# Moving the output weight's preparation out of the first batch's head and into its core

## The chip, the core and the metric

The kernel runs on one core of one Trainium2 chip. The metric is the device time of one execution in microseconds (us), as the median over several executions of the same program. All times below are in us unless they are marked ns.

Engines go by the names of the profile: PE is the matrix engine (PEld its weight load), DVE the vector engine, ACT the scalar engine, POOL the engine called `gpsimd` in the code, SP the one called `sync`, which here does nothing but issue DMAs. Each engine works through its own instructions strictly in order and waits on semaphores. A semaphore is a counter which other engines or DMAs raise.

## The reference

One transformer layer on four batches of 512 rows of width 512: a cross attention with 16 heads of width 128, whose keys and values come from two parts of a context (257 "image" rows, 255 "text" rows) with a projection of their own each, and a ternary feed-forward part. Cut to what matters here:

```python
def attention(x, context):
    img, txt = context[:, :257], context[:, 257:]
    q     = rms_norm(x @ q_w + q_b, nq_s)                 # 512 -> 2048, 16 heads of 128
    k_txt = rms_norm(txt @ k_w + k_b, nkt_s);  v_txt = txt @ v_w + v_b
    k_img = rms_norm(img @ ki_w + ki_b, nki_s); v_img = img @ vi_w + vi_b
    out = sdpa(q, k_txt, v_txt) + sdpa(q, k_img, v_img)   # two softmaxes, one per part
    return out @ o_w + o_b                                # o_w: 2048 x 512

x = x + attention(layernorm(x), ctx)
x = x + ffn(layernorm(x))                                 # ternary w1, w3, w2
```

The biases `v_b` and `vi_b` are carried through `o_w` once for all rows: `o_b + (v_b + vi_b) @ o_w` is one row that is added to every output row.

## The kernel before

The matmuls run on float16 pairs. Every float32 operand is split into a high and a low part, and each product is made of three matmuls (the helper `triple`). The six weights `WQ, WK, WKI, WV, WVI, WO` are cut into four chunks each, of 128 x 2048 numbers (1 MB). In the first batch each chunk is prepared once: it is loaded raw into a "unit" (`load_raw`, `UNIT_OF`), its mean square is summed (on ACT by `square_sum`, or for `WV` and `WVI` as a product of the chunk with itself on PE, `chunk_products`, whose diagonal DVE sums in `gram_diagonals`), that sum is added over the partitions by POOL (`statistics`, a `partition_all_reduce`), DVE makes a power-of-two scale of it (`weight_scales`), ACT writes the high part (`split_high`), DVE the low part (`split_low`), and SP stores the pair to DRAM (`store_split`). Later batches load the pairs back (`load`, `load_half`).

The batches run one after the other, each with a `head(b)` (the projections q and k, tile by tile, `j` from 0 to 15 for q and then again for k) and a `core(b)` (76 slots `s`; 64 of them start one 128-row unit of attention: scores, softmax, transposed probabilities by DMA, probabilities times values, and between them the jobs "v", values, and "o", output projection). All engines walk through the slots in the same written order with fixed lags: in slot `s` PE makes the scores of unit `s`, DVE the maxima of unit `s-1`, POOL negates these, ACT takes the exponentials, DVE the reciprocals of unit `s-2` and the low probabilities of unit `s-4`. The scores rotate through three PSUM banks, and the score matmul of unit `n` waits until the maxima of unit `n-3` are read. After the fourth batch comes the feed-forward part.

In the kernel before, the whole preparation of all six weights lies in `head(0)`. The chunks of `WO` come among those of `WV` and `WVI`, through three places: the two halves of `pt` (places 4 and 5) and `xt` (place 6). PE also makes the four bias rows (`bias_row`, eight small matmuls each, into banks 4, 4, 3 and 2) at the end of `head(0)` and in slot 0 of `core(0)`; DVE adds them up in `ob_row`, and `bias_spread` spreads the row over the partitions. ACT's `core(0)` begins only when every chunk is split:

```python
act.wait_ge(s_wlo, len(SPLITS))
```

POOL's work in a core slot is three `tensor_scalar` instructions and nothing else; after the last unit it runs

```python
pool.wait_ge(s_reh, b + 1)
pool.partition_all_reduce(warm[:, :], tiny[:, :], P, RMAX).then_inc(s_reh, 1)
context_max(b + 1)
```

that is, one all-reduce whose result nobody uses, and then one on the next context's maximum. Lines that the prediction names: L857 `affine_select` on POOL, L869 `statistics`, L875 POOL's cast of a q or k tile in the head, L914 POOL's negated maxima, L920 and L924 POOL's two other core instructions, L928 the all-reduce above, L976 `square_sum`, L983 `split_high`, L1168 exponentials, L1348 to L1352 `weight_scales`, L1377 `first_low` (a low part made by halves), L1387 `split_low`, L1698 DVE's bias row, L1755 maxima, L1771 low probabilities, L2124 PE's bias row.

Of the kernel before, what the change touches and what calls it, by code (L numbers as in the profile page):

```python
# [14 lines left out]
ALU = mybir.AluOpType  # L15
# [16 lines left out]
NC = 4  # L32
# [22 lines left out]
def build(nc, x, ctx_in, q_w, q_b, k_w, k_b, v_w, v_b, ki_w, ki_b, vi_w, vi_b, o_w, o_b,  # L55
          nq_s, nkt_s, nki_s, w1, w2, w3, out):
    ctx = ExitStack()
    with ctx:
# [307 lines left out]
        def wait(eng, s, value):  # L366

            if value > 0:
# [7 lines left out]
                  (WO, 0, 4), (WO, 1, 5), (WV, 0, 0), (WVI, 0, 1), (WO, 2, 6), (WO, 3, 4), (WV, 1, 2), (WVI, 1, 3)]  # L376
# [6 lines left out]
        for c_ in range(2):  # L383
# [4 lines left out]
                       [(WKI, 2), (WKI, 3)], [(WV, 3), (WVI, 3)], [(WV, 2), (WVI, 2)], [(WO, 0), (WO, 1)],  # L388
                       [(WV, 0), (WVI, 0)], [(WO, 2), (WO, 3)], [(WV, 1), (WVI, 1)]]
        G_Q01, G_Q23, G_K, G_KI01, G_KI23, G_V3, G_V2, G_O01, G_V0, G_O23, G_V1 = range(11)  # L390
        GROUP_OF = {e: g for g, es in enumerate(STAT_GROUPS) for e in es}

        def group_cols(g):
# [7 lines left out]
                   (WV, 2): 3, (WVI, 2): 0, (WV, 3): 6, (WVI, 3): 7, (WO, 0): 1, (WO, 1): 2,  # L401
                   (WV, 0): 4, (WVI, 0): 3, (WO, 2): 5, (WO, 3): 0, (WV, 1): 1, (WVI, 1): 2}
# [29 lines left out]
        def split_wait(eng, w, c):  # L432
# [10 lines left out]
            if (w, c) == (WO, 3):  # L443
                eng.wait_ge(s_obm, 1)
            if (w, c) == (WO, 2):
                eng.wait_ge(s_vl, L_ORDER.index(2) + 1)
            if (w, c) == (WO, 0):
                eng.wait_ge(s_vl, L_ORDER.index(3) + 1)
# [77 lines left out]
        ROW_BANKS = [bank[4], bank[4], bank[3], bank[2]]  # L526
        spread_bank = bank[3]
        ROW_SLOT, SPREAD_SLOT = 1, 6
# [37 lines left out]
        def _(sp):  # L566
# [44 lines left out]
            def first_head():  # L611
# [21 lines left out]
                load_raw(WO, 0)  # L633
                store_split(6)
                store_split(7)
                load_raw(WO, 1)
                store_split(8)
                store_split(9)
                load_raw(WV, 0)
                store_split(10)  # L640
                store_split(11)
                load_raw(WVI, 0)
                store_split(12)
                store_split(13)
                load_raw(WO, 2)
                store_split(14)
                load_raw(WO, 3)
                store_split(15)
                load_raw(WV, 1)
                store_split(16)  # L650
                load_raw(WVI, 1)
                store_split(17)
                store_split(18)
                store_split(19)
                sp.dma_start(xres[:, :, :], x_view[0]).then_inc(s_xres, 16)
                for n in range(20, 24):
                    store_split(n)
                for t in (4, 5, 6):
                    sp.wait_ge(s_wst[t], 16 * [e[2] for e in SPLITS].count(t))
# [78 lines left out]
            def weights(b, u):  # L738
# [28 lines left out]
            def core(b):  # L767

                for u in range(NU):
# [78 lines left out]
        def _(pool):  # L848
# [28 lines left out]
            def head(b):  # L877
# [14 lines left out]
                for j in range(H):  # L892
# [5 lines left out]
                    if b == 0 and j == 7:  # L898
                        statistics(G_O01)
                    if b == 0 and j == 12:  # L900
                        statistics(G_V0)
                    if b == 0 and j == 13:
                        statistics(G_O23)
                    if b == 0 and j == 15:
                        statistics(G_V1)

            def core(b):

                for s in range(NU + LAG_REC):
# [7 lines left out]
                    if 0 <= u < NU:  # L917
# [41 lines left out]
        def _(act):  # L959
# [10 lines left out]
            def square_sum(w, c):  # L970
# [5 lines left out]
                act.activation(halves(junk.rearrange("p a n -> p (a n)")), chunk, ACT.Square, scale=2.0 ** -20,  # L976
# [77 lines left out]
            def head(b):  # L1054
# [33 lines left out]
                for j in range(H):  # L1088
# [5 lines left out]
                    if b == 0 and j == 12:  # L1094
                        square_sum(WO, 2)
                        square_sum(WO, 3)
# [1167 lines left out]
```

## Time and profile before

| | us |
|---|---|
| median of 3 runs | 1244.68 |
| lowest and highest | 1244.09 and 1247.98 |
| profiled execution, its own time | 1244.37 |
| span of that execution, first to last instruction | 1242.5 |
| busy: PE, DVE, ACT, POOL | 1177.9, 1079.8, 883.9, 465.9 |

The span is what the views divide; 1.9 us of the execution's own time lie outside it. Busy shares are averages over stages with different limits, so each stage is read by itself. In the first batch, `head(0)` ends near 165 us after the span's start, `core(0)` runs from there to about 318, and the head of the second batch starts near 350.

### The profile page before, as it was taken

To read this page: it belongs to the slowest core of one execution; us is meant where nothing else is said; L and a number is where in the kernel's file an instruction comes from. 1 tells how busy PE (TensorE), PEld (TensorE's weight loads), DVE (VectorE), ACT (ScalarE), POOL (GpSimd) and SP (SyncE) were. 2 spreads that over 40 slices of the span, in tenths; PEclk is the share of its full clock that TensorE was granted. 3 is DMA by queue.
4 is the path that set the end of the run, shared out by engine and by line. 5 is a ranking of instruction groups with operands and counts; after the bars stand their busy time and mean duration, and the time that the engine had idled before them with its cause. 6 is when DMAs were issued, how large, how long until landed. Compare 5 with 4: busy or idle time off the path is not lost.

```text
span 1242.5 us, 21297 instructions
## 1 busy us (share of the span) xinstructions
PE 1177.9 (95%) x6279; PEld 610.0 (49%) x6279; DVE 1079.8 (87%) x3041; ACT 883.9 (71%) x2009; POOL 465.9 (37%) x963
## 2 busy tenths in 40 slices
PE   4997789999999999999999999999999999999998
PEld 2475444434447744444458544444486443444443
DVE  6899879999978699999867799999596999978885
ACT  6989837877377678775487578773865887746774
POOL 1323214555234245553143255550341555542330
PEclk9998899999999999999999999999999999999999
DMA  9958947998795869997959599979875899796454
GB/s 347 397 206 308 368 179 174 183 225 162 174 303 166 286 172 213 194 194 153 288 170 296 164 215 187 212 149 231 261 206 214 211 193 199 153 266 158 104 114 98
DMA packets 404828, 263.82 MB, mean 212 GB/s; under 512 B 348229, under 2 KB 365253, under 8 KB 393450
## 3 DMA queue, kind: packets, MB, share of 16 engines
q1 hardware_dynamic: 404416, 262.36, 80.3%
q8 instruction: 51, 0.84, 0.3%
q14 instruction: 63, 0.52, 0.1%
q10 hardware_dynamic: 298, 0.11, 0.0%
HBM read 138.91 MB, written 36.86 MB: 141 GB/s over the span
## 4 chain that ended last, share of the span: by engine, by line
PE 49%; DVE 16%; issue 12%; ACT 6%; POOL 3%; DMA 1%; SPq 0%; DVEq 0%; ACTq 0%
PE psum L1941 13%; PE psum L1943 13%; PE psum L1942 13%; DVE ring L1771 6%; PE psum L2213 5%; ACT ring L1168 5%; POOL snmax L914 3%; DVE ring L1755 3%; PE psum L2223 3%; DVE xres L1725 1%; DVE smax L1755 1%; DVE vt L1688 1%; DVE qt L1789 1%; DVE kt L1307 0%; PE psum L2063 0%
## 5 line engine op out<-in xcount | busy, mean ns | idle before, releaser
L1168 ACT ACTIVATE ring<-ring,snmax 128x257 f32<-128x257 f32 (+1 forms) x512 | 254.7, 500 | 121.6 <-POOL snmax L914 121.3
L1941 PE MATMUL psum<-xc,ws 128*128 128x255 f16 (+2 forms) x768 | 239.5, 312 | 13.9 <-DVE ws L1387 7.2
L1942 PE MATMUL psum<-xc,ws 128*128 128x255 f16 (+2 forms) x768 | 239.5, 312 | 0.0
L1943 PE MATMUL psum<-xc,ws 128*128 128x255 f16 (+2 forms) x768 | 239.4, 312 | 0.0
L1755 DVE CUSTOM_DVE_ANT_0 ring<-psum,rob,rq 128x257 f32<-128x257 f32 (+1 forms) x512 | 224.9, 477 | 2.7 <-PE psum L1943 2.7
L1771 DVE SCALAR_TENSOR_TENSOR ring<-ring,srp 128x257 f16<-128x257 f32 (+1 forms) x512 | 222.7, 479 | 0.3 <-ACT ring L1177 0.3
L914 POOL TENSOR_SCALAR snmax<-smax 128x2 f32<-128x2 f32 x256 | 85.5, 334 | 270.4 <-DVE smax L1755 270.4
L924 POOL TENSOR_SCALAR ring<-ring,srec 128x255 f16<-128x255 f32 x256 | 141.4, 552 | 24.3
L1177 ACT ACTIVATE ring<-ring,srp 128x257 f16<-128x257 f32 x256 | 127.8, 499 | 1.5 <-POOL srp L920 1.5
L875 POOL CAST kt<-ring 128x512 f16<-128x512 f32 x64 | 70.4, 1109 | 118.1 <-ACT ring L1041 118.1
L1941 PE MATMUL psum<-pt,vt 128*128 128x512 f16 x256 | 97.0, 379 | 9.2 <-DMA pt<-ring 8.1
L1941 PEld LDWEIGHTS psum<-xc,ws 128*128 128x128 f16 x768 | 76.5, 100 | 55.0 <-DVE ws L1387 11.8
L1941 PE MATMUL psum<-kt,qt 128*128 128x512 f16 x256 | 97.5, 381 | 5.8 <-DVE smax L1755 4.6
L1941 PE MATMUL psum<-ws,qt 128*128 128x512 f16 x256 | 97.0, 379 | 3.3 <-DVE qt L1789 3.3
L1941 PE MATMUL psum<-ws,xc 128*128 128x512 f16 x256 | 97.0, 379 | 0.0
L1942 PE MATMUL psum<-kt,qt 128*128 128x512 f16 x256 | 97.0, 379 | 0.0
L1943 PE MATMUL psum<-kt,qt 128*128 128x512 f16 x256 | 97.0, 379 | 0.0
L1943 PE MATMUL psum<-ws,xc 128*128 128x512 f16 x256 | 97.0, 379 | 0.0
L1943 PE MATMUL psum<-ws,qt 128*128 128x512 f16 x256 | 97.0, 379 | 0.0
L1942 PE MATMUL psum<-ws,qt 128*128 128x512 f16 x256 | 97.0, 379 | 0.0
L1942 PE MATMUL psum<-ws,xc 128*128 128x512 f16 x256 | 97.0, 379 | 0.0
L1943 PE MATMUL psum<-pt,vt 128*128 128x512 f16 x256 | 97.0, 379 | 0.0
(285 smaller groups left out, 2415.1 us busy)
## 6 DMA issues: line engine op xcount, KB each, us to landing
ws<-w_split SPq DMA_DIRECT2D x50, 1024.0 KB, 6.8
ws<-w_split SPq DMA_DIRECT2D x60, 512.0 KB, 5.1
w_split<-ws SPq DMA_DIRECT2D x16, 1024.0 KB, 5.1
vt<-in_L_ffn_w_dram SPq DMA_DIRECT2D x8, 704.0 KB, 7.7
w_split<-pt SPq DMA_DIRECT2D x5, 1024.0 KB, 8.5
ffn_t<-vt SPq DMA_DIRECT2D x3, 1408.0 KB, 10.0
qt<-in_L_xattn_q_w_dram SPq DMA_DIRECT2D x8, 512.0 KB, 10.2
vt<-in_ctx_dram SPq DMA_DIRECT2D x4, 1024.0 KB, 5.2
```

The costliest lines, as they stand in the source:

```text
L875: pool.tensor_copy((qt, kt)[ph][:, 0, j, :], bufa[:, j % 4, :]).then_inc(s_qkh, 1)
L914: pool.tensor_scalar(snmax[:, n % 8, :], smax[:, n % 8, :], -1.0, None, ALU.mult)\
L924: pool.tensor_scalar(probs(n)[:, N_IMG:S], exps(n)[:, N_IMG:S], srec[:, n % 8, 1:2], SP_, ALU.mult, ALU.mult).then_inc(s_pht, 1)
L1168: e = act.activation(exps(n)[:, c0:c1], exps(n)[:, c0:c1], ACT.Exp, bias=snmax[:, n % 8, k:k + 1], accum_out=ssum[:, n % 8, k:k + 1])
L1177: act.activation(probs(n)[:, 0:N_IMG], exps(n)[:, 0:N_IMG], ACT.Copy, scale=srp[:, n % 8, 0:1]).then_inc(s_phi, 1)
L1755: ins = dve.tensor_tensor_reduce(out=exps(n)[:, c0:c1], in0=bank[n % 3][:, c0:c1], in1=rkb[:, c0:c1], scale=rq[:, 2, u % NT:u % NT + 1], s ...
L1771: ins = dve.scalar_tensor_tensor(out=probs(n)[:, S + c0:S + c1], in0=exps(n)[:, c0:c1], scalar=srp[:, n % 8, k:k + 1], in1=probs(n)[:, c0:c1],
L1941: pe.matmul(dst, lh, rh, start=first, stop=False)
L1942: pe.matmul(dst, lh, rl, start=False, stop=False)
L1943: return pe.matmul(dst, ll, rh, start=False, stop=last)
L2213: mm = pe.matmul(dst[:, 0:n], f_xqt[:, t % 4, k * P:(k + 1) * P], w[:, k * F + c0:k * F + c0 + n], start=(k == 0), stop=(k == NK - 1))
L2223: mm = pe.matmul(down_bank(t), f_hqt[t % 2][:, k * P:(k + 1) * P], w2t[:, k * D:(k + 1) * D], start=(k == 0), stop=(k == NF - 1))
```

## The change

The four chunks of `WO` are taken out of `head(0)`. Only chunk 0's raw load, its square sum (ACT, k tile 12), its all-reduce (POOL, k tile 14) and its scale (DVE, k tile 15) stay there. All four chunks now go through one raw unit (`xres`) and one place (`xt`), one after the other, in slots of `core(0)`: the high part on ACT in slots 1, 10, 19 and 28, the low part on DVE by halves in the two slots behind, the store and the next raw load on SP at those units, the bias row on PE in slots 6, 16, 25 and 33 (all in bank 3, on DVE one slot later), the spread in slot 40. For chunks 1 to 3 the square sum on ACT and the all-reduce on POOL stand two slots ahead of the split, in slots 8, 17 and 26, and the scale on DVE in slots 10, 19 and 28. The residual `x` is loaded into `xres` behind the last chunk. The batch's own loads of `WO` move from units 12 and 28 to 26 and 40. The chunks `WV` 0, 1 and `WVI` 0, 1 take the units that come free and are prepared one or two k tiles earlier. PE, ACT and SP no longer wait for `WO` or the bias rows ahead of the first slots.

```diff
-                  (WO, 0, 4), (WO, 1, 5), (WV, 0, 0), (WVI, 0, 1), (WO, 2, 6), (WO, 3, 4), (WV, 1, 2), (WVI, 1, 3)]
+                  (WV, 0, 0), (WVI, 0, 1), (WV, 1, 2), (WVI, 1, 3), (WO, 0, 6), (WO, 1, 6), (WO, 2, 6), (WO, 3, 6)]
...
+        row_bank = bank[3]
+        O_SPLIT_SLOTS, O_ROW_SLOTS, O_SPREAD_SLOT = [1, 10, 19, 28], [6, 16, 25, 33], 40
...
+            def next_output_chunk(c):
+                if c < NC - 1:
+                    load_raw(WO, c + 1)
+                else:
+                    sp.wait_ge(s_wlo, made(WO, c))
+                    sp.dma_start(xres[:, :, :], x_view[0]).then_inc(s_xres, 16)
+                store_split(made(WO, c) - 1)
...
-                for u0, w0, c0, w1, c1 in ((5, WV, 3, WVI, 3), (12, WO, 0, WO, 1), (28, WO, 2, WO, 3)):
+                o_at = (12, 28) if b else (26, 40)
+                if b == 0 and u in o_at:
+                    sp.wait_ge(s_wst[6], 16 * (4 if u == o_at[0] else 6))
+                for u0, w0, c0, w1, c1 in ((5, WV, 3, WVI, 3), (o_at[0], WO, 0, WO, 1), (o_at[1], WO, 2, WO, 3)):
...
+                    if b == 0 and u in O_SPLIT_SLOTS:
+                        next_output_chunk(O_SPLIT_SLOTS.index(u))
                     if n == 0:
-                        sp.wait_ge(s_obm, NC)
+                        sp.wait_ge(s_vl, L_ORDER.index(3) + 1)
...
                         pool.tensor_scalar(probs(n)[:, N_IMG:S], exps(n)[:, N_IMG:S], srec[:, n % 8, 1:2], SP_,
                                            ALU.mult, ALU.mult).then_inc(s_pht, 1)
+                    if b == 0 and s + 2 in O_SPLIT_SLOTS[1:]:
+                        statistics(G_O + O_SPLIT_SLOTS.index(s + 2))
...
+                if w == WO and c:
+                    act.wait_ge(s_wst[6], 16 * (2 + c))
+                    act.wait_ge(s_obm, c)
+                    squares = split_target(made(w, c) - 1, 0).bitcast(BF16)
...
-                    act.wait_ge(s_wlo, len(SPLITS))
+                    act.wait_ge(s_wlo, made(WVI, 1))
...
+                    if b == 0 and s in O_SPLIT_SLOTS:
+                        split_high(WO, O_SPLIT_SLOTS.index(s))
+                    if b == 0 and s + 2 in O_SPLIT_SLOTS[1:]:
+                        square_sum(WO, O_SPLIT_SLOTS.index(s + 2))
...
+                    if b == 0 and s in O_SPLIT_SLOTS[1:]:
+                        weight_scales(G_O + O_SPLIT_SLOTS.index(s))
+                    if b == 0 and s == O_SPLIT_SLOTS[-1] + 1:
+                        o_scales(0)
+                    for half in range(2):
+                        if b == 0 and s - 1 - half in O_SPLIT_SLOTS:
+                            output_low(O_SPLIT_SLOTS.index(s - 1 - half), half)
+                    if b == 0 and s - 1 in O_ROW_SLOTS:
+                        bias_row(O_ROW_SLOTS.index(s - 1))
...
-                if g == 0:
-                    pe.wait_ge(s_ssr, 1)
-                if g == 1:
-                    pe.wait_ge(s_obr, 1)
-                if g >= 2:
-                    pe.wait_ge(s_qks, 32)
+                wait(pe, s_olo, (0, 1, 3, 5)[g])
...
-                        if b == 0:
-                            pe.wait_ge(s_obr, 2)
...
-                        if n == 2:
-                            pe.wait_ge(s_obr, NC)
...
-                            if b == 0:
-                                bias_row(3)
...
+                        if b == 0 and s in O_ROW_SLOTS:
+                            bias_row(O_ROW_SLOTS.index(s))
...
-                            if b == 0 and h == 0:
+                            if b == 0 and h in (0, 2, 4, 6):
+                                pe.wait_ge(s_obr, h // 2 + 1)
+                            if b == 0 and h == 8:
                                 pe.wait_ge(s_obb, 1)
```

The new function `output_low` is `split_low` by halves: one half of 128 x 1024 numbers per slot, the second half raises `s_wlo`.

## Rows read from the trace of the kernel before

**Rows 1.** Busy time by stretch (first batch: end of head, core's start, rest of core)
```profile
core 0: us, PE busy (x) PEld busy (x) DVE busy (x) ACT busy (x) POOL busy (x), PEclk, DMA share, GB/s
93.60:164.80 71.20, 56.17 (x366) 35.47 (x363) 64.48 (x102) 57.18 (x73) 19.91 (x16) 0.86 0.85 319
164.80:206.00 41.20, 37.70 (x166) 16.87 (x167) 31.67 (x112) 24.09 (x68) 12.29 (x31) 0.96 0.61 171
206.00:317.00 111.00, 106.53 (x486) 46.21 (x485) 110.00 (x398) 87.68 (x284) 61.29 (x159) 1.00 0.92 186
```

**Rows 2.** Waits, 206 to 317: us in total, times, longest
```profile
ACT ring L1168 <- POOL snmax L914: 23.3, 27, 1.2
```

**Rows 3.** Chain of waits, part of core: start, us, what
```profile
237.66 0.35 DVE ring L1755
...
238.63 0.46 POOL snmax L914
...
239.53 0.69 ACT ring L1168 x3
```

**Rows 4.** Configuration records of POOL by line: min/median/max ns, first and last start
```profile
L857 POOLq MODIFY_POOL_CONFIG  x2: 1/1/1, 1.8 to 1.9; - x2
...
L914 POOLq MODIFY_POOL_CONFIG  x8: 11/11/85, 152.5 to 947.7; - x8
...
L928 POOLq MODIFY_POOL_CONFIG  x6: 11/11/11, 319.6 to 838.8; - x6
```

**Rows 5.** POOL in order of time: start, us, instruction, [idle before, releaser]
```profile
1.92 0.28 POOL L857 TENSOR_SCALAR_AFFINE_SELECT ident<-ident 128x128 f32<-128x128 f32 x1 [0.31 <-issue]
...
311.96 0.21 POOL L914 TENSOR_SCALAR snmax<-smax 128x2 f32<-128x2 f32 x1 [0.25 <-DVE smax L1755]
...
314.51 0.45 POOL L914 TENSOR_SCALAR snmax<-smax 128x2 f32<-128x2 f32 x1 [1.29 <-DVE smax L1755]
...
318.34 0.92 POOL L924 TENSOR_SCALAR ring<-ring,srec 128x255 f16<-128x255 f32 x1
325.40 0.38 POOL L928 PARTITION_ALL_REDUCE warm<-tiny  x1 [6.13 <-issue]
...
428.08 0.61 POOL L875 CAST kt<-ring 128x512 f16<-128x512 f32 x1 [2.02 <-ACT ring L1041]
440.25 0.26 POOL L914 TENSOR_SCALAR snmax<-smax 128x2 f32<-128x2 f32 x1 [11.55 <-DVE smax L1755]
```

**Rows 6.** Instructions by line: busy us, mean ns of one, idle before
```profile
L1387 DVE SCALAR_TENSOR_TENSOR pt<-vt,sw,pt 128x2048 f16<-128x2048 f32 x4 | 9.4, 2347 | 0.4 <-ACT pt L983 0.4
...
L983 ACT ACTIVATE pt<-vt,sw 128x2048 f16<-128x2048 f32 x4 | 8.0, 2003 | 2.1 <-DVE pt L1387 1.3 <-issue 0.4 <-ACT acc_q L1134 0.4
...
L1698 DVE SCALAR_TENSOR_TENSOR ob_row<-psum,bso,ob_row 2x512 f32<-2x512 f32 x4 | 3.0, 739 | 0.1
...
L1377 DVE SCALAR_TENSOR_TENSOR ws<-qt,sw,ws 128x1024 f16<-128x1024 f32 x2 | 2.6, 1280 | 0.6 <-ACT ws L989 0.6
```

**Rows 7.** DVE in order of time, one weight's scale and its low part
```profile
138.43 0.16 DVE L1348 TENSOR_SCALAR fb<-astat 128x2 uint32<-128x2 uint32 x1
...
139.10 0.21 DVE L1370 TENSOR_SCALAR csv<-uw,csc 128x1 f32<-128x1 f32 x1
141.18 2.35 DVE L1387 SCALAR_TENSOR_TENSOR ws<-xres,sw,ws 128x2048 f16<-128x2048 f32 x1 [1.87 <-ACT ws L983]
```

**Rows 8.** PE in order of time, after a wait and in core's first slot
```profile
98.43 0.37 PE L1941 MATMUL psum<-xc,ws 128*128 128x257 f16 x1 [4.57 <-DVE ws L1387]
...
170.30 2.58 PE L2124 MATMUL psum<-pt,bvs 128*2 128x512 f16 x8
```

**Rows 9.** DMA issues: count, KB each, median us from issue to landing
```profile
vt<-in_L_xattn_o_w_dram SPq DMA_DIRECT2D x3, 1024.0 KB, 7.4
w_split<-xc SPq DMA_DIRECT2D x3, 1024.0 KB, 8.5
```

**Rows 10.** Busy time behind PE's wait (columns as in rows 1)
```profile
98.40:103.50 5.10, 5.07 (x24) 3.56 (x25) 5.00 (x10) 5.01 (x6) 0.40 (x1) 0.50 0.97 307
```

More of the change, by code:

```diff
@@ L387, in build @@
         STAT_GROUPS = [[(WQ, 0), (WQ, 1)], [(WQ, 2), (WQ, 3)], [(WK, c) for c in range(NC)], [(WKI, 0), (WKI, 1)],
[L388 to L390 removed]
+                       [(WKI, 2), (WKI, 3)], [(WV, 3), (WVI, 3)], [(WV, 2), (WVI, 2)], [(WV, 0), (WVI, 0)],
+                       [(WV, 1), (WVI, 1)], [(WO, 0)], [(WO, 1)], [(WO, 2)], [(WO, 3)]]
+        G_Q01, G_Q23, G_K, G_KI01, G_KI23, G_V3, G_V2, G_V0, G_V1, G_O = range(10)
         GROUP_OF = {e: g for g, es in enumerate(STAT_GROUPS) for e in es}
@@ L442, in split_wait @@
                 eng.wait_ge(s_qk, SPLIT_FREE[w, c])
-            if (w, c) == (WO, 3):
-                eng.wait_ge(s_obm, 1)
-            if (w, c) == (WO, 2):
+            if (w, c) == (WO, 0):
                 eng.wait_ge(s_vl, L_ORDER.index(2) + 1)
-            if (w, c) == (WO, 0):
-                eng.wait_ge(s_vl, L_ORDER.index(3) + 1)
+            if w == WO:
+                wait(eng, s_obm, c)
             if (w, c) == (WVI, 3):
@@ L632, in first_head @@
                 store_split(5)
-                load_raw(WO, 0)
+                load_raw(WV, 0)
                 store_split(6)
                 store_split(7)
-                load_raw(WO, 1)
+                load_raw(WVI, 0)
                 store_split(8)
                 store_split(9)
[L639 to L648, printed above, removed]
+                load_raw(WO, 0)
+                for n in range(10, 13):
+                    store_split(n)
                 load_raw(WV, 1)
-                store_split(16)
+                for n in range(13, 16):
+                    store_split(n)
                 load_raw(WVI, 1)
[L652 to L656, printed above, removed]
-                    store_split(n)
-                for t in (4, 5, 6):
-                    sp.wait_ge(s_wst[t], 16 * [e[2] for e in SPLITS].count(t))
+                for n in range(16, 20):
+                    store_split(n)
+                for t, n in ((4, 1), (5, 1), (6, 2)):
+                    sp.wait_ge(s_wst[t], 16 * n)
+            def next_output_chunk(c):
[5 more added lines that the diff above has]
+                store_split(made(WO, c) - 1)
             def turn_x_halves(b):
@@ L897, in head @@
                         statistics(G_V2)
-                    if b == 0 and j == 7:
-                        statistics(G_O01)
-                    if b == 0 and j == 12:
+                    if b == 0 and j == 11:
                         statistics(G_V0)
                     if b == 0 and j == 13:
-                        statistics(G_O23)
-                    if b == 0 and j == 15:
                         statistics(G_V1)
+                    if b == 0 and j == 14:
+                        statistics(G_O)
             def core(b):
@@ L975, in square_sum @@
                 wait(act, s_ast, n_ast[0])
-                act.activation(halves(junk.rearrange("p a n -> p (a n)")), chunk, ACT.Square, scale=2.0 ** -20,
+                if w == WO and c:
+                    act.wait_ge(s_wst[6], 16 * (2 + c))
+                    act.wait_ge(s_obm, c)
+                    squares = split_target(made(w, c) - 1, 0).bitcast(BF16)
+                else:
+                    squares = halves(junk.rearrange("p a n -> p (a n)"))
+                act.activation(squares, chunk, ACT.Square, scale=2.0 ** -20,
                                bias=tiny[:, 0:1], accum_out=stat[:, col:col + 1]).then_inc(s_ast, 1)
@@ L1669, in chunk_steps, with output_low @@
                     v_scales(0)
-                    o_scales(0)
-                    split_low(WO, 3)
-                    bias_row(1)
+                if j == 15:
+                    weight_scales(G_O)
+            def output_low(c, half):
+                n, col = made(WO, c) - 1, STAT_COL[WO, c]
+                dve.wait_ge(s_whi, n + 1)
+                ins = dve.scalar_tensor_tensor(out=split_target(n, 1)[:, half, :], in0=source(WO, c)[0][:, half, :],
+                                               scalar=sw[:, col:col + 1], in1=split_target(n, 0)[:, half, :],
+                                               op0=ALU.mult, op1=ALU.subtract)
+                if half:
+                    ins.then_inc(s_wlo, 1)
             def v_low(b, c, i):
@@ L2130, in bias_spread @@
                 pe.wait_ge(s_obr, NC)
-                pe.matmul(spread_bank, ones[0:2, :], ob_row[0:2, :], start=True, stop=True).then_inc(s_obm, 1)
+                pe.wait_ge(s_olo, 7)
+                pe.matmul(row_bank, ones[0:2, :], ob_row[0:2, :], start=True, stop=True).then_inc(s_obm, 1)
             def half_job(b, job, half):
```

63 lines of the change are left out of this document (17 added, 46 removed).

## The prediction

> **What bounds the kernel now.** I read the busy time by stretch first, since the change touches two stages with different limits. From 93.6 to 164.8, the last two thirds of the first batch's k tiles, DVE is busy 64.5 of 71.2 us, ACT 57.2, PE 56.2 [rows 1]. All three work on each chunk in turn (ACT's high part, DVE's low part, PE's tile), so this stage is set by DVE with some idle time that it spends behind ACT, as the 1.87 us before one low part [rows 7]. From 164.8 to 206, the first dozen slots of the core, PE is the fullest (37.7 of 41.2) and DVE has 9.5 us to spare. From 206 to 317 DVE is busy 110.0 of 111.0 us [rows 1]: whatever DVE is given there is added to the time.
>
> The next view is what else stands in that last stretch. ACT's exponentials wait 27 times in 53 units for POOL's negated maxima, 23.3 us in all [rows 2], and the chain of waits goes, in every second slot, from DVE's maxima over POOL's L914 and ACT's L1168 back to DVE: 237.66, 238.63, 239.53 [rows 3]. POOL is busy only 61.3 of the 111 us [rows 1], but it is a link in the chain: a stop of POOL stops ACT, and DVE one or two slots later. That makes POOL's instructions the ones to look at, and they hold a surprise. Wherever POOL goes from its `tensor_scalar` instructions to an all-reduce or back, the trace has a pair of configuration records: at L914 four pairs, one for each entry into a core, at L928 three, one for each way out [rows 4]. On the way out the all-reduce starts 6.13 us behind the last core instruction, for no wait that the profile shows [rows 5]. Casts and all-reduces, as they alternate in the head, have no such records between them.
>
> **The change, part by part.** The sum is made against the profiled execution's own 1244.37 us (span 1242.5 and 1.9 around it), 0.3 below the median of the runs, which changes nothing.
>
> *Head, taken away.* DVE loses four low parts, 4 x 2.27 (2.35 each, 0.08 of it overlapped with the next) = 9.1 [rows 6, 7]; the scales of two groups less the one that stays, 0.7 (138.43 to 139.10 is one) [rows 7]; two bias rows with their factor, 2 x 0.9 = 1.8 [rows 6]; the output factors 0.3. That is 12 us. ACT loses four high parts and three square sums of 2.0 each, 14 us [rows 6]. PE loses three bias rows. So DVE's own saving is the limit; walking the k tiles once more without these pieces, the waits behind ACT's high parts stay [rows 7] and the last `WVI` chunk, whose load now leaves earlier, comes in time. I take 11 us, with 7 (new waits for the chunks' statistics) and 14 (ACT's whole saving) as bounds.
>
> *Core's start.* PE loses the fourth bias row, 2.5 us right on the path ahead of the second score matmul [rows 8], and the spread; it gets chunk 0's bias row (eight matmuls, 1.9) in slot 6. Net -1.6. Chunk 0's high part (2.0 on ACT), its low halves (2 x 1.2 on DVE [rows 6]) and its row fall into DVE's 9.5 spare us [rows 1]: 0, or +3 if that cover is gone. ACT, SP and PE begin without waiting for `WO`; DVE's last low part came later than those, so this is in the 11 us.
>
> *Rest of the core, DVE.* Chunks 1 to 3 bring six half low parts, 6 x 1.2 = 7.2; three scales, 3 x 0.7 = 2.1; three bias rows, 3 x 0.9 = 2.7; the spread 0.6 and the output factors 0.3. Together 12.9 [rows 6, 7], all on the full engine. Bounds: 10 (part of chunk 1's still in spare time) and 14.
>
> *Rest of the core, ACT and PE.* Each high part (2.0 [rows 6]) stands ahead of an exponential. ACT has 0.44 us idle per unit [rows 2], and DVE's half low part behind it takes 1.2; I count 0.4 for each of three, 1.2. PE's three rows of 1.9 and its new waits (for bank 3 to be read, for the row to be summed) lie under DVE's longer slots: 0, up to 2.
>
> *DMAs.* The three raw loads and four stores (7.4 and 8.5 us to land [rows 9]) are issued by SP behind the transposes of the unit before, some three slots after the split. The square sum of the next chunk stands seven slots after it, so both have about four slots, 8 us. If they land 2 or 3 us late, ACT's square sum waits, but in just those slots POOL stands still for longer anyway (next). `x` in `xres` is wanted in slot 36 and lands about then: 0, up to 2.
>
> *Core, POOL.* Three all-reduces now stand among the `tensor_scalar` instructions of slots 8, 17 and 26. By the pattern of rows 4 each needs a pair of records ahead of it and one behind it: six switches more. The way in is measured, 6.13 us [rows 5]. The all-reduce takes 0.4. The way back is not seen bare: each time it lies under a wait, for at most 11.55 us [rows 5]; and at the program's start one such pair stands before an `affine_select` that begins after 0.31 us [rows 4, 5]. The nearest row is the way in, the same pair of records after the same kind of switch, so I take 6.1, and keep 0.3 and 11.5 as ends. Then POOL stands still for 6.1 + 0.4 + 6.1 = 12.6 us. It would have been idle for 1.29 or 0.25 us there [rows 5], and one unit in two has about 1 us of slack in the chain; I take off 1.6. So 11 us for each, 33 in all, with 3 x 5.2 = 16 and 3 x 16.5 = 49 as ends. No work covers it: DVE's next reciprocal needs the exponential, the moved low parts stand two or three slots behind the stop, and the scale (slots 10, 19, 28) waits for this all-reduce itself.
>
> The Trainium skill (GPSIMD Engine Reference, section Instruction dispatch) says that the first call into a freshly loaded GpSimd kernel pays a load of about 6 us, given as 5.95, which shows as no instruction in the profile. That speaks against this change: by it both directions cost the same, each stop would be 5.95 + 0.4 + 5.95 - 1.6 = 10.7 and the total an estimate of 1278. The trace agrees for the way in (6.13); for the way back no row shows it, and where the sum would be by the 0.31 of L857 is rival 1.
>
> *PE's clock.* While POOL stands still PE runs dry too. Behind a wait of 4.57 us [rows 8] PE's granted clock was 0.50 for the next 5.1 us, the 1.2 GHz level [rows 10], so PE does half the work there, 2.5 us lost. Two scores are ready in their banks by then, two slots or 4 us of DVE's work, so I count 0, and up to 2.5 for each stop.
>
> *Sum:* -11 - 1.6 + 12.9 + 1.2 + 33 = +34.5, 1244.4 + 34.5 = **1279 us**. Without POOL's term the change is about even, +1.5: the DVE work leaves one stage that DVE bounds and enters another.
>
> **Rivals.**
> 1. *The way back is nearly free.* For it: the 0.31 us at L857; against it: there POOL may have had the right code from the start, and L914 has the same records as L928. Stop 6.1 + 0.4 + 0.3 - 1.6 = 5.2, times 3 = 16: +17, **1261**.
> 2. *The stops are longer*: the way back takes up to 11.5, or late loads and PE's slow clock come on top (3 x 2.5, and 2 for `x`). +43 to +55, **1293** in the middle.
> 3. *No stop*: the switches run beside other work, or all-reduce and `tensor_scalar` share their code here. Against it: all seven pairs at L914 and L928 stand at just these changes [rows 4]. +1.5, **1246**, no change to measure.
> 4. *Faster.* No stop, and the head gives back ACT's whole 14 us, while the core takes only the 10 us that DVE has no room for: -14 - 1.6 + 10 + 1.2 = -4.4, **1240**. It decides only if a stop costs under 1.5 us each; the 6.13 us speak against it.
>
> **How the numbers follow.** Forecast (both ways some 6 us) 0.65, rival 1 0.16, rival 2 0.10, rival 3 0.06, rival 4 0.03. About 0.3%, 3.7 us, can be told from no change. Faster 0.03, same 0.06, slower 0.91. The forecast's own range is 1270 to 1287 (head 7 to 14, DVE 10 to 14, clock). To leave out no more than 2 in 10, the range takes in rival 1's middle and the near half of rival 2: 1258 to 1291.
>
> **What would show it.** POOL in order of time in the first core: three all-reduces of L869, each with about 6 us before and 6 us after it without an instruction; configuration records at L869 and L914 up by three pairs each. DVE idle for some 11 us at three places about 20 to 30 us apart, with the exponentials as releaser; elsewhere in the core DVE still over 95% busy. DVE's part of the head over near 154, not 164.8 [rows 1]. PE's granted clock under 1 behind each stop. If L914 follows the all-reduce within 1 us of its maxima, rival 1 holds; if the all-reduce follows at once, rivals 3 and 4. The prediction is wrong if the stretches of DVE idle are missing, or if the head ends later than 158.

## The result, and the profile after

The changed kernel takes **1289.1 us** (median, 1287.8 to 1291.7) where the kernel before takes 1244.9 in the same runs: 1.0353 times as long, 95% interval 1.0328 to 1.0378, or +44.2 us. The forecast was +34.5. The profiled execution, at 1291.7 us the slowest of the four, has a span of 1289.7 us, +47.2.

Busy time by stretch of the changed kernel (end of the head, the core's start, the rest of the first core, the way to the next head), the counterpart of [rows 1]:

```profile
core 0: us, PE busy (x) PEld busy (x) DVE busy (x) ACT busy (x) POOL busy (x), PEclk, DMA share, GB/s
93.60:155.30 61.70, 46.29 (x348) 32.06 (x347) 51.73 (x89) 43.53 (x63) 15.13 (x15) 0.89 0.61 227
155.30:163.90 8.60, 6.68 (x27) 3.44 (x26) 7.61 (x28) 1.84 (x3) 0.00 (x0) 0.80 0.53 215
163.90:363.30 199.40, 158.40 (x660) 64.62 (x658) 150.11 (x510) 126.53 (x362) 79.20 (x195) 0.90 0.77 174
363.30:396.20 32.90, 31.56 (x147) 14.15 (x146) 29.45 (x64) 8.79 (x14) 2.64 (x4) 1.00 0.88 215
```

The same four stretches of the kernel before, cut at the same instructions, are its end of the head of 71.2 us, and these:

```profile
164.80:172.90 8.10, 4.60 (x17) 2.60 (x18) 6.77 (x28) 1.84 (x3) 0.00 (x0) 0.79 0.45 185
172.90:319.60 146.70, 142.23 (x646) 61.66 (x647) 137.49 (x486) 111.93 (x352) 75.29 (x192) 1.00 0.86 182
319.60:349.80 30.20, 28.86 (x135) 12.85 (x134) 28.98 (x63) 8.78 (x14) 2.63 (x4) 1.00 0.91 220
```

The head ends 9.5 us earlier, and the first core is 52.7 us longer. DVE's busy time grew there by 12.6 us only (150.11 less 137.49); its idle time grew by 40.1 (from 9.2 to 49.3). The stretch behind the core costs another 2.7 and the core's start 0.5.

The waits of the changed kernel from 155 to 361 (us in total, times, longest), against [rows 2], say who stood idle:

```profile
ACT ring L1165 <- POOL snmax L913: 65.6, 34, 10.5
...
DVE srec L1766 <- ACT ring L1165: 38.0, 7, 13.4
...
POOL snmax L913 <- issue: 22.1, 3, 8.2
POOL astat L870 <- issue: 18.7, 3, 6.3
...
POOL ring L923 <- DMA pt<-ring: 12.9, 9, 2.6
...
DVE xc L1670 <- ACT xc L990: 5.5, 4, 2.8
ACT ring L1174 <- DMA pt<-ring: 5.5, 5, 1.8
```

"issue" is time for which no wait explains that the engine did nothing: three times ahead of an all-reduce (L870), three times ahead of the first negation behind it (L913). The configuration records went up as [rows 4] let one expect, six at the all-reduce, where there were none before, and six more at L913:

```profile
L870 POOLq MODIFY_POOL_CONFIG  x6: 11/11/11, 185.9 to 259.7; - x6
...
L913 POOLq MODIFY_POOL_CONFIG  x14: 5/12/83, 147.4 to 994.7; - x14
```

POOL of the changed kernel in order of time at the three places (compare [rows 5]), and under it DVE's reciprocals behind them:

```profile
191.76 0.40 POOL L870 PARTITION_ALL_REDUCE astat<-stat  x1 [6.20 <-issue]
200.37 0.25 POOL L913 TENSOR_SCALAR snmax<-smax 128x2 f32<-128x2 f32 x1 [8.20 <-issue]
...
230.89 0.40 POOL L870 PARTITION_ALL_REDUCE astat<-stat  x1 [6.17 <-issue]
238.49 0.25 POOL L913 TENSOR_SCALAR snmax<-smax 128x2 f32<-128x2 f32 x1 [7.20 <-issue]
...
265.63 0.40 POOL L870 PARTITION_ALL_REDUCE astat<-stat  x1 [6.31 <-issue]
272.72 0.25 POOL L913 TENSOR_SCALAR snmax<-smax 128x2 f32<-128x2 f32 x1 [6.69 <-issue]
```

```profile
201.78 0.17 DVE L1766 RECIPROCAL srec<-ssum 128x2 f32<-128x2 f32 x1 [13.44 <-ACT ring L1165]
...
239.90 0.17 DVE L1766 RECIPROCAL srec<-ssum 128x2 f32<-128x2 f32 x1 [9.91 <-ACT ring L1165]
...
274.13 0.17 DVE L1766 RECIPROCAL srec<-ssum 128x2 f32<-128x2 f32 x1 [11.16 <-ACT ring L1165]
```

So the chain of [rows 3] is there, stretched: POOL stands still for 13.4 to 14.8 us, the exponentials come late, and DVE idles 13.4, 9.9 and 11.2 us, together 34.5, by chance the number that was forecast for the whole change. The switch is what costs, not the all-reduce: ten more all-reduces of L870 in the first head, most of them among casts, have neither configuration records nor idle time for which no wait is found. This reading suggests that the stops explain nearly everything. The experiments show that it counts part of the loss twice.

### The profile page after: what moved, and what is told of

It is laid out like the page before. It is cut to its first block, busy times and chain, and to the rows that moved or that the text cites. A ratio compares the mean times of both kernels' runs of the same rounds, so it can differ in the third digit from the quotient of the medians.

```text
span 1289.7 us, 21331 instructions
## 1 busy us (share of the span) xinstructions
PE 1190.6 (92%) x6279; PEld 611.3 (47%) x6279; DVE 1080.5 (84%) x3053; ACT 885.0 (69%) x2009; POOL 466.2 (36%) x965
## 4 chain that ended last, share of the span: by engine, by line
PE 50%; DVE 16%; issue 13%; ACT 10%; DMA 6%; POOL 3%; SPq 1%; ACTq 0%; DVEq 0%; POOLq 0%
PE psum L1949 14%; PE psum L1950 14%; PE psum L1951 14%; PE psum L2210 5%; DVE ring L1773 4%; ACT ring L1165 4%; PE psum L2220 3%; DMA pt<-ring 3%; DVE ring L1757 3%; POOL snmax L913 2%; DMA w_split<-xc 2%; ACT rob L983 1%; ACT ws L990 1%; DVE ws L1388 1%; DVE smax L1757 1%
## 5 line engine op out<-in xcount | busy, mean ns | idle before, releaser
L913 POOL TENSOR_SCALAR snmax<-smax 128x2 f32<-128x2 f32 x256 | 86.9, 339 | 282.2 <-DVE smax L1757 259.2
L1949 PE MATMUL psum<-kt,qt 128*128 128x512 f16 x256 | 99.4, 388 | 35.7 <-DVE smax L1757 34.6
L1949 PE MATMUL psum<-pt,vt 128*128 128x512 f16 x256 | 98.9, 386 | 12.0 <-DMA pt<-ring 9.3
L876 POOL CAST kt<-ring 128x512 f16<-128x512 f32 x64 | 66.0, 1040 | 117.2 <-ACT ring L1048 117.2
L1949 PE MATMUL psum<-ws,qt 128*128 128x512 f16 x256 | 97.0, 379 | 3.8 <-DVE qt L1797 3.8
L1950 PE MATMUL psum<-kt,qt 128*128 128x512 f16 x256 | 98.8, 386 | 0.0
L1949 PE MATMUL psum<-ws,xc 128*128 128x512 f16 x256 | 98.8, 386 | 0.0
L1951 PE MATMUL psum<-kt,qt 128*128 128x512 f16 x256 | 98.7, 386 | 0.0
L1950 PE MATMUL psum<-ws,xc 128*128 128x512 f16 x256 | 98.6, 385 | 0.0
L1951 PE MATMUL psum<-ws,xc 128*128 128x512 f16 x256 | 98.4, 384 | 0.0
L1950 PE MATMUL psum<-pt,vt 128*128 128x512 f16 x256 | 98.4, 384 | 0.0
L1951 PE MATMUL psum<-pt,vt 128*128 128x512 f16 x256 | 98.3, 384 | 0.0
L1951 PE MATMUL psum<-ws,qt 128*128 128x512 f16 x256 | 97.0, 379 | 0.0
```

Of the source, the lines that this page charges most:

```text
L876: pool.tensor_copy((qt, kt)[ph][:, 0, j, :], bufa[:, j % 4, :]).then_inc(s_qkh, 1)
L913: pool.tensor_scalar(snmax[:, n % 8, :], smax[:, n % 8, :], -1.0, None, ALU.mult)\
L1949: pe.matmul(dst, lh, rh, start=first, stop=False)
L1950: pe.matmul(dst, lh, rl, start=False, stop=False)
L1951: return pe.matmul(dst, ll, rh, start=False, stop=last)
```

## The experiments

"Core" below is the stretch from the first maxima to the last reciprocal of the first batch, read from each profile: 145.7 us before (DVE idle 9.2), 198.4 after (idle 49.2).

**The stops alone.** The kernel before with three all-reduces of a constant:

```diff
                         pool.tensor_scalar(probs(n)[:, N_IMG:S], ...).then_inc(s_pht, 1)
+                    if b == 0 and s in (8, 17, 26):
+                        pool.partition_all_reduce(warm[:, :], tiny[:, :], P, RMAX)
```

> The kernel before with nothing moved: only three all-reduces of a one-column constant are put into GpSimd's list in the first batch's core, behind the work of slots 8, 17 and 26, where the changed kernel has its three. The theory that the stops are the bulk of the loss, each made of the configuration on the way in (6.2 us after) and on the way back (6.7 to 8.2 us after): VectorE stands idle some 11 us at each of three places as it did after (13.4, 9.9, 11.2), so 1245 + 34 = 1279 us, 1274 to 1284. The rival that the stops after were long because chunk work was late around them (square sums, splits, loads) and a bare all-reduce is half hidden: 1255 to 1265 us. A second rival, that only the first switch is paid: 1256 us.

Measured 1282.8 us against 1244.7, ratio 1.0305 (1.0290 to 1.0321): +38.1, 12.7 for each stop, as the theory had it. Its POOL and DVE, as above:

```profile
204.34 0.38 POOL L927 PARTITION_ALL_REDUCE warm<-tiny  x1 [7.80 <-issue]
211.61 0.25 POOL L914 TENSOR_SCALAR snmax<-smax 128x2 f32<-128x2 f32 x1 [6.89 <-issue]
...
238.60 0.38 POOL L927 PARTITION_ALL_REDUCE warm<-tiny  x1 [7.16 <-issue]
246.21 0.25 POOL L914 TENSOR_SCALAR snmax<-smax 128x2 f32<-128x2 f32 x1 [7.22 <-issue]
...
269.22 0.38 POOL L927 PARTITION_ALL_REDUCE warm<-tiny  x1 [6.07 <-issue]
276.38 0.25 POOL L914 TENSOR_SCALAR snmax<-smax 128x2 f32<-128x2 f32 x1 [6.78 <-issue]
```

```profile
213.02 0.17 DVE L1766 RECIPROCAL srec<-ssum 128x2 f32<-128x2 f32 x1 [13.12 <-ACT ring L1170]
...
247.61 0.17 DVE L1766 RECIPROCAL srec<-ssum 128x2 f32<-128x2 f32 x1 [13.44 <-ACT ring L1170]
...
277.79 0.17 DVE L1766 RECIPROCAL srec<-ssum 128x2 f32<-128x2 f32 x1 [11.76 <-ACT ring L1170]
```

DVE's three gaps (38.3) are the whole difference. POOL stands still for 14.4 us on average, DVE for 12.8, so 1.6 of each stop is slack. Both rivals fall: a bare all-reduce is not hidden, and the way back is paid as the way in is.

**The stops taken out, sums on TensorE.** A product with ones takes the place of the all-reduce:

```diff
-                        statistics(G_O + O_SPLIT_SLOTS.index(s + 2))      # POOL
+                pe.wait_ge(s_ast, square_sums(STAT_GROUPS[:g + 1]))
+                pe.wait_ge(s_obr, c)
+                pe.matmul(row_bank[:, 0:1], ones[:, :], stat[:, col:col + 1], start=True, stop=True).then_inc(s_osum, 1)
```

> The changed kernel with its three in-core all-reduces taken from GpSimd: each chunk's column of square sums is summed over the partitions by one 128 x 128 by 128 x 1 product of ones on TensorE, into the bank of the bias rows, and VectorE reads it there. Nothing is left out, all moved work stays moved. The theory (34.5 us of VectorE's idle time are the stops, the rest of the change costs about 10): 1289 - 36 = 1253 us, 1249 to 1257, still slower than before by some 8 us (VectorE's busy time in the core +12.6, its waits for the high parts 5.5, head -9.5), no configuration record within the core. The rival that the stops only hide other waits (late squares, split-high parts, loads of the next chunk) that come to light when they go: 1265 us or more. The rival that the move itself pays once the stops are gone: under 1241 us.

Measured 1270.9 us, ratio 1.0211 (1.0197 to 1.0225). That is 18 back, not 36: the first theory fails, and the rival's 1265 or more holds. The waits show why the replacement was not neutral (TensorE waits for ScalarE's squares, and with it every score queued behind):

```profile
PE psum L2133 <- ACT xc L982: 14.6, 3, 5.1
```

**The low halves one slot later**, on top of that kernel:

```diff
-                        if b == 0 and s - 1 - half in O_SPLIT_SLOTS:
+                        if b == 0 and s - 2 - half in O_SPLIT_SLOTS:
```

> As the kernel with the sums on TensorE, and VectorE's two low halves of each chunk one slot later (slots s+2 and s+3 in place of s+1 and s+2). Nothing is left out. The theory that VectorE's waits of 2.78, 1.51, 0.99 and 0.26 us for the chunk's high part are a loss of their own: about 4 us less than that kernel, so 1249 us if it gives 1253. The rival that VectorE then waits for something else in that slot (maxima or exponentials behind ScalarE's 2 us of high part and 2 us of squares): no difference, within 1 us.

Measured 1266.8, ratio 1.0175 (1.0154 to 1.0197), 4.1 less than its pair. The intervals of the two touch, so this is likely rather than sure; the waits of DVE for the high parts, 9.2 us in that kernel, are gone from its list.

**The stops taken out, with nothing in their place.**

```diff
+                a = astat[:, 14:15] if g > G_O else astat[:, c0:c1]      # chunk 0's sum for chunks 1 to 3
```

> The changed kernel without its three in-core all-reduces and with nothing in their place: the scales of chunks 1 to 3 are worked out from chunk 0's sum of squares, so the partition sums of those three chunks are left out; their square sums, splits, stores and loads stay. The sums on TensorE gave 1270.9 us, with TensorE waiting 14.6 us at three places for ScalarE's squares. Theory one: that wait took the place of the stops, so without either the time is 1289 - 35 = 1254 us (1250 to 1258). Theory two: the stops hid other lateness (transposes behind loads, high parts), which remains here: 1267 to 1272, as with the sums on TensorE.

Measured 1262.3, ratio 1.0149 (1.0136 to 1.0163). It lies between the two theories: the sums on TensorE, with their waits, had cost 8.6, but 17.3 us of loss stay without any stop. So within the change the stops are worth 26.9 (44.2 less 17.3), against 38.1 alone. The waits of this kernel, against those of the changed kernel above, show what the stops had covered, and what not:

```profile
POOL ring L923 <- DMA pt<-ring: 14.1, 8, 3.9
...
DVE xc L1670 <- ACT xc L988: 10.4, 4, 6.4
...
ACT vt L1145 <- DMA acc_q<-v_last: 4.8, 1, 4.8
ACT ring L1172 <- DMA pt<-ring: 4.3, 5, 1.7
ACT xc L981 <- DMA w_split<-xc: 4.2, 3, 2.1
```

DVE waits 10.4 us for high parts here, 5.5 with the stops. The waits for transposed slots (`pt<-ring`, on POOL and ScalarE) come to 18.4 us in both. ScalarE in order of time shows the longest of DVE's waits being made: a row of values lands late, and the high part is queued behind it. In the changed kernel the transfer of the same row is issued at 194.1 us, while POOL stands still, and the row is used at 204.6 without a wait.

```profile
191.34 0.67 ACT L1138 ACTIVATE vt<-psum,svs 128x512 f16<-128x512 f32 x1
196.79 0.72 ACT L1145 ACTIVATE vt<-acc_q,gsc 1x512 f16<-1x512 f32 x1 [4.78 <-DMA acc_q<-v_last]
197.41 1.99 ACT L988 ACTIVATE xc<-xres,sw 128x2048 f16<-128x2048 f32 x1
```

**The sums on TensorE, placed four slots behind the squares.**

```diff
-        O_SPLIT_SLOTS, O_ROW_SLOTS, O_SPREAD_SLOT = [1, 10, 19, 28], [6, 16, 25, 33], 40
+        O_SPLIT_SLOTS, O_ROW_SLOTS, O_SPREAD_SLOT = [1, 12, 21, 30], [6, 17, 26, 34], 40     # sums at 12, 21, 30; squares stay at 8, 17, 26
```

> Nothing is left out. As the kernel with the sums on TensorE, but the sums stand four slots behind the squares (TensorE slots 12, 21, 30, in the other values' bank), the splits of chunks 1 to 3 two slots later and their bias rows a slot later. Theory one (TensorE's wait for the squares was the new stall): 1255 us, 1251 to 1260. Theory two (the remaining lateness is elsewhere): 1266 to 1271.

Measured 1261.1, ratio 1.0134 (1.0121 to 1.0147): nothing left out, between the two theories, nearer to the first, and as fast as the kernel without any sum. Its splits also stand two slots later than in that kernel, which may save time of its own (the low halves one slot later, above, likely gave some 4 us), so it is not shown that the sums cost nothing. Placed so, 28 of the change's 44 us are gone, and 16 remain.

**Only the loads back moved**, on the kernel before:

```diff
-                ... (12, WO, 0, WO, 1), (28, WO, 2, WO, 3)):
+                ... (26 if b == 0 else 12, WO, 0, WO, 1), (40 if b == 0 else 28, WO, 2, WO, 3)):
```

> The kernel before with one part of the change alone: in the first batch's core the four output-weight pairs are loaded back at slots 26 and 40 in place of 12 and 28. With one chunk prepared in the core 31 to 39 of the slots took 23.6 us where before took 16.7, with the transposes landing late. The theory that the loads' new places, beside the transposes and the next batch's x, cost by themselves: 1248 to 1251 us. The rival that only loads together with the stores and the x of the residual crowd: 1245 us, within 1.5.

Measured 1246.9, ratio 1.0010 (1.0001 to 1.0018): +1.9 between the medians, 0.1 to 2.2 by the interval. That is between the two, a small cost of its own at most.

**One chunk prepared, and none.** The first leaves out chunks 1 to 3, the second all four; a pair that is already there is stored and used in their place:

```diff
-                    if b == 0 and s in O_SPLIT_SLOTS:
-                        split_high(WO, O_SPLIT_SLOTS.index(s))
+                    if b == 0 and s == O_SPLIT_SLOTS[0]:                  # gone too in the second
+                        split_high(WO, 0)
```

> The kernel with the sums on TensorE, but of the output weight only chunk 0 is prepared in the core; the loads, square sums, high and low parts of chunks 1 to 3 are left out, and chunk 0's pair is stored and used in their places (the four stores, the bias rows and the scale steps stay). It shows what the head gives back with only a quarter of the moved work to pay. The theory (head -9.5, VectorE +0.8 to +3.2 and one wait of 2.8 us in the core, up to 2.7 behind the core): 1240 us, 1237 to 1244. Against the kernel with all four chunks the difference is the price of three chunks: 3 x (2.35 + 0.3) on VectorE and 2.8 of waits, some 11 us. The rival that the head's gain is lost again behind the head whatever is moved: 1245 us, as before.

> The changed kernel with the preparation of the output weight left out altogether, all four chunks of it (raw loads, square sums, high and low parts); the pair of another weight that lies in the same place is stored four times and used in its stead, scales from another column; stores, bias rows, loads back and scale steps stay. It shows what the head gives back with nothing to pay but the moved stores and loads. Theory (head -8.6, four scale steps +0.9, +2.2 behind the core as with one chunk): 1239 us, 1236 to 1242. The rival that the head's gain is eaten by the moved stores and loads: 1245 us or more. With one chunk prepared the time was 1248.3, so the difference is the price of one chunk in the first slots: 9 us by the first, 3 by the second.

Measured 1248.3 (1.0040, 1.0026 to 1.0054) and 1248.5 (1.0028, 1.0014 to 1.0041). The 1240 and 1239 of the theories were missed, the rivals were nearer. Neither kernel is faster than before although almost all the work is gone, and chunk 0's part in slots 1 to 3 cannot be seen in the time, as far as runs can tell that spread over 4 us in the first kernel and 9 in the second. Both still carried three waits of the values' products from the kernel with the sums on TensorE, so a clean pair was run, none prepared, waits removed; in its second kernel the four stores and `x` go back into the head:

```diff
-                                pe.wait_ge(s_sw, G_O + h // 2 + 2)        # both kernels
...
-                        next_output_chunk(O_SPLIT_SLOTS.index(u))         # second kernel only
+                sp.dma_start(xres[:, :, :], x_view[0]).then_inc(s_xres, 16)
+                for n in range(18, 24):
+                    store_split(n)
```

> The kernel without any preparation of the output weight (1248.5 us; left out as there), and without the three waits of the values' products for the scale steps, which that kernel still carried and which its trace shows as 3.1 us on TensorE. Expected by those waits' share: 1246 us, 1244 to 1248. If they lay beside other work: 1248.5. It is the pair of the next kernel.

> As the kernel beside it (no preparation of the output weight, no leftover waits), but the four stores of the stand-in pair and the residual's x load are issued at the end of the head, as before the change; only the loads back stay at slots 26 and 40. Theory: what eats the head's 8.6 us when no chunk is prepared is the core's DMA queue, stores and x beside the transposes, shown by GpSimd's 13.8 and ScalarE's 8.2 us of waits for transposed slots (none before): 1240 us, 1237 to 1243, the waits for transposes back to a few us. Rival: the moved DMAs are innocent and the gain of the head was never one (what the head leaves, the core's first slots pay): 1246 us, as the kernel beside it.

Measured 1243.9 (0.9991, 0.9981 to 1.0001) and 1238.8 (0.9951, 0.9939 to 0.9963), both against 1244.6. The first is just under its range of 1244 to 1248, the second in its own, and the rival's 1246 falls. The transfers alone, four stores and `x`, are worth 5.0 us (2 to 8 by the ends of the two intervals). Waits for transposed slots, first kernel, then second (the kernel before has no such wait on POOL or ScalarE):

```profile
POOL ring L921 <- DMA pt<-ring: 12.6, 8, 3.7
ACT ring L1169 <- DMA pt<-ring: 6.5, 6, 3.0
```

```profile
POOL ring L922 <- DMA pt<-ring: 2.6, 2, 1.4
...
ACT ring L1170 <- DMA pt<-ring: 1.1, 2, 0.6
```

A place of the ring is free again when its transpose has landed; where that is late, the next probabilities, on POOL and on ScalarE, wait for a place.

The steps add up, each as busy and idle time of DVE in the core (columns as above; before, second kernel, first kernel, without stops, after):

```profile
172.00:317.70 145.70, 141.23 (x642) 61.08 (x640) 136.49 (x486) 110.62 (x350) 74.02 (x190) 1.00 0.86 181
```

```profile
162.40:311.20 148.80, 145.58 (x664) 63.19 (x662) 139.10 (x502) 110.97 (x350) 74.42 (x190) 1.00 0.90 196
```

```profile
162.60:316.90 154.30, 148.25 (x664) 63.59 (x662) 139.46 (x502) 111.60 (x350) 73.53 (x190) 0.98 0.90 205
```

```profile
161.20:333.70 172.50, 152.05 (x658) 63.37 (x657) 148.97 (x511) 124.75 (x360) 77.38 (x190) 0.95 0.87 202
```

```profile
162.90:361.30 198.40, 157.40 (x654) 64.17 (x653) 149.19 (x510) 125.03 (x360) 77.92 (x193) 0.90 0.77 175
```

The last column is read from one profiled execution each, up to 2.6 us from the median of its kernel, so it need not add up to the step's time.

| step | time, each against before in its own runs | the step | in the core: DVE busy, DVE idle |
|---|---|---|---|
| head relieved, loads back late | -5.8 | -5.8 | +2.6, +0.5 |
| four stores and `x` in the core | -0.8 | +5.0 | +0.4, +5.1 |
| the chunks' work in the core, with three raw loads | +17.3 | +18.1 | +9.5, +8.7 |
| three stops | +44.2 | +26.9 | +0.2, +25.7 |

**The least dose.** The kernel before with chunk 2's split alone in slots 1 to 3, statistics in the head:

```diff
-                  (WO, 0, 4), (WO, 1, 5), (WV, 0, 0), (WVI, 0, 1), (WO, 2, 6), (WO, 3, 4), (WV, 1, 2), (WVI, 1, 3)]
+                  (WO, 0, 4), (WO, 1, 5), (WV, 0, 0), (WVI, 0, 1), (WO, 3, 4), (WV, 1, 2), (WVI, 1, 3), (WO, 2, 6)]
...
+                    if n == 1:                                            # 17 in the second kernel
+                        store_split(made(WO, 2) - 1)
+                        sp.dma_start(xres[:, :, :], x_view[0]).then_inc(s_xres, 16)
```

> Nothing is left out. The kernel before with the least dose of the change: of the output weight only chunk 2's split goes from the head into the first core's slots 1 to 3 (ScalarE's high part 2.0 us, two VectorE halves of 1.28, its bias row at slot 5, its store and the residual's x behind slot 1); its load, square sum and statistics stay in the head, so no all-reduce is in the core; VectorE's low part of 2.35 us leaves the head. With chunk 0 alone prepared in those slots the time was as without any chunk (1248.3 against 1248.5), so a chunk in the first slots looked free. If so: 1244.9 - 2.4 = 1242.5 us, faster than both kernels. The rival that VectorE pays the same 2.4 us in the core and the head's time comes to nothing: 1245 us, within 1. The rival that store and x beside the transposes cost as they did with no chunk (5.0 us for four stores and x): 1246 to 1247.

> Nothing is left out. The kernel with one chunk moved (1250.2 us), its store and the residual's x issued behind slot 17 in place of slot 1. There slots 8 to 15 took 27.9 us (21.6 before), with ScalarE waiting 6.0 us for a small row of values that was issued in the same microsecond as those two transfers. The theory that the transfers in that place are the loss: 1250.2 - 6 = 1244 to 1246 us, no slower than before. The rival that the moved split itself delays those slots: 1249 to 1251.

Measured 1250.2 (1.0041, 1.0028 to 1.0055) and 1247.5 (1.0029, 1.0018 to 1.0040), both slower than before. The first is above the theory and both rivals, the second between its theory and its rival. The place of the loss follows the store and `x`: with them at slot 1, slots 8 to 15 took 27.9 us (21.6 before), and ScalarE waited 6.0 for a late row of values; with them at slot 17 that wait is 0.7, slots 8 to 15 took 22.1, and slots 24 to 31 20.5 (17.5 before). (The row that ScalarE waits for was issued at 203.3 us, 15 us behind the store, not beside it as the second expectation says.) Slots 0 to 7, where the split stands, took 21.4 in both (22.9 before), so the split itself does not delay them. The head gained nothing, first maxima at 172.6 and 172.2 (172.0 before), but that is not clean: the chunk's raw place had to be swapped with that of a `WV` chunk, whose load came later for it.

No kernel that computes everything beat the one before. The table shows why for all four chunks at these places: without any chunk work and with the stores where they were, 5.8 us are to be gained, and the chunks' low parts alone bring DVE 9.5 in the core.

## Why the prediction was right, and where its steps missed

*Direction, place and mechanism* held: POOL's changes between `tensor_scalar` and all-reduce, three gaps of DVE with the exponentials as releaser, six more records at each of L870 and L913. The total held only within its widened range, and not by its own terms. 1289.1 lies above the forecast's own 1270 to 1287, in the part that the range took in from rival 2 ("the stops are longer", with late loads on top). That it came as near as 10 us is luck in part: the stops were put 6 us too dear within the change, everything else 16 us too cheap.

*POOL's stops, +33.* Alone 38.1, within the change 26.9. The way in was as the exit all-reduce had shown in the changed kernel (6.13 [rows 5]; 6.17 to 6.31 now), but up to 7.80 with the stops alone. The way back, taken as 6.1, is 6.7 to 8.2. The slack of 1.6 taken off each stop is what the stops alone show (14.4 less 12.8), so the two switches were the mis-sized part, some 0.9 us each. The Trainium skill (GPSIMD Engine Reference, section Instruction dispatch) has a load of 5.95 us at a freshly loaded kernel's first call: the changed kernel's rows agree with it for the way in, and the way back is longer than that by 0.7 to 2.3 us. Why the term came out smaller within the change is told below.

*"Without POOL's term the change is about even, +1.5"* is the step that failed: it measured +17.3, and rival 3's 1246 would have been 1262 had there been no stop. The sign "elsewhere in the core DVE still over 95% busy" failed with it: behind the maxima of unit 12, outside the two gaps that lie there, DVE is 93% busy (99% before). Three terms made it; their sizes are measured, but only the stores and `x` were taken out by themselves:

- *DMAs, 0 (to 2)*, measured 5.0 for the stores and `x`; the share of the three raw loads is in the +18.1 of the chunks' work and was not taken apart. The prediction asked when the raw loads and stores land and not what they do to the transposes that SP issues among them. DVE's idle time grew by 5.1 in the core with these transfers.
- *ACT's high parts, 1.2*, counted for chunks 1 to 3, measured 2.7 as DVE's waits for these with the stops and 8.1 without (5.5 and 10.4 with chunk 0's). The prediction counted ScalarE's 2.0 us per part against its slack, but not what stands ahead of the part in its queue: without the stops the late row (4.78) and the squares, which wait for the store of the chunk before (4.2), since they write to its place.
- *Head, -11, and core's start, -1.6.* The head ended 9.5 earlier, and the core's start was 0.5 longer. In the time, 5.8 of it was left in the kernel without chunk work and with the stores in the head. That kernel still has the late loads back (up to 2) and, in the core, scales and bias rows of `WO` (DVE +2.6), which the prediction counts under DVE; the rest was not separated. The stretch behind the core, +2.7, was not foreseen, and its cause stays open.

*DVE, +12.9* in the rest of the core was about right. The 12.6 above are for the whole core and also hold chunk 0's low part; behind the maxima of unit 12 DVE's busy time grew by 8.9, as chunk 1's scale and low part, some 3.2 of the 12.9, had come before. *Chunk 0 in DVE's spare time, 0,* agrees with the pair of one chunk and none (1248.3, 1248.5) within their spread. *PE's clock, 0,* agrees with the trace, though no run took it apart: behind the stops it was granted 0.55, 0.50 and 0.50, at or near the lower of its two levels (1.2 of 2.4 GHz), while TensorE had little to do and ScalarE, working off its queue, was the full engine. DVE's waits for TensorE's scores did not grow (first line below, 1.0 us; 2.7 before).

```profile
DVE ring L1757 <- PE psum L1951: 1.0, 2, 0.6
...
200.40:205.50 5.10, 0.61 (x2) 0.28 (x3) 3.62 (x15) 4.85 (x14) 2.61 (x8) 0.55 0.30 59
239.00:244.00 5.00, 1.64 (x4) 0.58 (x5) 3.15 (x14) 5.00 (x12) 2.95 (x8) 0.50 0.27 52
273.00:278.00 5.00, 0.75 (x2) 0.28 (x3) 3.76 (x16) 4.99 (x12) 2.53 (x7) 0.50 0.27 52
```

The terms of the forecast were -12.6, +14.1, 0 and +33; as measured in the table they are -5.8, +18.1, +5.0 and +26.9, where the table's steps are not cut quite as the terms (DVE's scales and rows are in the first, the raw loads in the second). The stops' share came out smaller because other waits, of DVE for high parts and for exponentials above all, were made up for while everything else stood still. That covering is shown by two subtractions (38.1 alone, 26.9 on top of the rest) and by DVE's idle time: 23.5 us without the stops, 14.7 outside the three gaps with them. Which wait is covered by which stop was not tried one by one; the late row is the case that the trace shows.

## What to carry to other kernels

An engine that is half idle can still be the worst place for one more instruction, if that instruction makes it change what it runs: look for configuration records and unexplained time around each kind of operation. Idle time at a stop is no measure of what its removal gives back; take the stop out, with nothing in its place, and take it in alone, and compare. When work moves from a stage to another, price its stores and loads against the transfers that already feed the new stage, and put the bare move (no work, only transfers) on the chip before the rest.

## What was not expected of the hardware

Going back from an all-reduce to `tensor_scalar` took 6.7 to 8.2 us in six places, longer than most of the ways in (6.1 to 7.8; the one at the program's start, 9.9 in the kernel before, is longer still). In the core some 5 MB of further stores and loads beside the transposes cost 5.0 us (2 to 8) while the DMA engines' mean busy share was 0.90 with them in the core and 0.90 without: the share did not tell the two kernels apart, the waits for transposed slots did (19.1 against 3.7 us).
